# Text stage: distances over widths by two wide broadcast instructions, one-hot characters by one instruction

### What does this kernel compute?

```python
amps = emb[byte_sequence]
onehot = jnp.transpose(jax.nn.one_hot(byte_sequence, 64), (0, 2, 1))
h = gelu(_conv1d(onehot, w1, b1, 3))
h = gelu(_conv1d(h, w2, b2, 2))
amps = amps * sigmoid(_conv1d(h, w3, b3, 1))[:, 0, :, None]
lp = locality_shapes[byte_sequence]
center = byte_pos[None, :] + lp[..., 0] * 0.05
xd = continuous_positions[:, None, :] - center[..., None]
for s in range(4):
    width = abs(lp[..., 1]) * multiscale_widths[s] + 1e-05
    z = xd / width[..., None]
    basis = exp(-0.5 * z * z) * cos(phase[..., None] + TWO_PI * z)
    basis_total += basis * (amp_scale[..., None] * scale_weights[s] ** 2)
semantic_field = einsum('bsp,bsd->bpd', basis_total, amps)
```

### What does the change do?

The distance from the centre is written once for 128 x 512 elements to a new tile `away`, and z is its product with the reciprocal widths, over 128 x 2048 elements, with both operands broadcast. Positions are free for the next load after the first of the two. The characters are loaded by two transfers, one for each half of the partitions and a column apart, into a tile of 129 columns whose unused column holds -1; one instruction over all partitions compares them. The semaphore of the one-hot tile counts one for each step instead of two.

```diff
-        ids = sb("ids", [P, FOUR, TXT_T], I32)
+        IDS_W = TXT_T + 1
+        ids = sb("ids", [P, FOUR, IDS_W], I32)
+        away = sb("away", [P, FOUR, TXT_T])
...
-                    wait(sp, s["onehot_done"], 2 * i)
-                    sp.dma_start(ids[:, :, :].rearrange("p b t -> p (b t)"),
-                                 n.in_ids[0, bass.ds(i * 512, 512)].partition_broadcast(P)).then_inc(s["ids_in"], 16)
-                    wait(sp, s["z_done"], i - 1)
+                    wait(sp, s["onehot_done"], i)
+                    for half in range(2):
+                        sp.dma_start(ids[C * half:C * half + C, :, 1 - half:1 - half + TXT_T],
+                                     n.in_ids[0, bass.ds(i * 512, 512)].partition_broadcast(C).rearrange("p (b t) -> p b t", b=FOUR)).then_inc(s["ids_in"], 16)
+                    wait(sp, s["away_done"], i - 1)
...
-                        pe.wait_ge(s["onehot_done"], 2 * i + 4)
+                        pe.wait_ge(s["onehot_done"], i + 2)
...
-                        for b in range(FOUR):
-                            for k in range(SC):
-                                last = V.tensor_scalar(z[:, k, b, :], pos[:, v, b, :], center[:, v, b:b + 1], inv_w[:, v, b, k:k + 1],
-                                                       ALU.subtract, ALU.mult)
-                        last.then_inc(s["z_done"], 1)
+                        V.tensor_tensor(away[:, :, :], pos[:, v, :, :], center[:, v, :].unsqueeze(2).broadcast_to([P, FOUR, TXT_T]),
+                                        ALU.subtract).then_inc(s["away_done"], 1)
+                        dve.wait_ge(s["away_done"], i)
+                        V.tensor_tensor(z[:, :, :, :], away[:, :, :].unsqueeze(1).broadcast_to([P, SC, FOUR, TXT_T]),
+                                        inv_w[:, v, :, :].rearrange("p b k -> p k b").unsqueeze(3).broadcast_to([P, SC, FOUR, TXT_T]),
+                                        ALU.mult).then_inc(s["z_done"], 1)
...
-                        dve.wait_ge(s["ids_in"], 16 * (i + 2))
+                        dve.wait_ge(s["ids_in"], 32 * (i + 2))
...
-                        for half in range(2):
-                            V.tensor_scalar(onehot[C * half:C * half + C, :, 3 - half:3 - half + TXT_T], ids[C * half:C * half + C, :, :],
-                                            K("vocab")[C * half:C * half + C, :], None, ALU.is_equal).then_inc(s["onehot_done"], 1)
+                        V.tensor_scalar(onehot[:, :, 2:2 + IDS_W], ids[:, :, :], K("vocab"), None, ALU.is_equal).then_inc(s["onehot_done"], 1)
...
+                for half in range(2):
+                    G.memset(ids[C * half:C * half + C, :, TXT_T * half:TXT_T * half + 1], -1).then_inc(s["ids_edged"], 1)
+                pool.wait_ge(s["ids_edged"], 2)
```

More of the change, by code:

```diff
@@ L390, in text @@
         names = ("parts_hi parts_mid parts_done ids_in onehot_done c1_ready gelu1_done c2_ready gelu2_done ctx_ready emb_ready "
-                 "gates_done loc_done gates_eased factor_done amps_done width_made width_eased shift_made params_done z_done "
-                 "clamped squared bell_done rounded frac_done wave_done packet_done field_ready field_copied zeroed")
+                 "gates_done loc_done gates_eased factor_done amps_done width_made width_eased shift_made params_done away_done z_done "
+                 "clamped squared bell_done rounded frac_done wave_done packet_done field_ready field_copied zeroed ids_edged")
         s = {name: ctx.enter_context(nc.semaphore("t_" + name)) for name in names.split()}
@@ L578, in body @@
                     if pre:
-                        dve.wait_ge(s["ids_in"], 16 * (i + 2))
+                        dve.wait_ge(s["ids_in"], 32 * (i + 2))
                         wait(dve, s["emb_ready"], i + 1)
                         if isinstance(i, int) and i < 0:
+                            dve.wait_ge(s["ids_edged"], 2)
                             dve.wait_ge(s["zeroed"], 1)
-                        for half in range(2):
-                            V.tensor_scalar(onehot[C * half:C * half + C, :, 3 - half:3 - half + TXT_T], ids[C * half:C * half + C, :, :],
-                                            K("vocab")[C * half:C * half + C, :], None, ALU.is_equal).then_inc(s["onehot_done"], 1)
+                        V.tensor_scalar(onehot[:, :, 2:2 + IDS_W], ids[:, :, :], K("vocab"), None, ALU.is_equal).then_inc(s["onehot_done"], 1)
                     if old:
```

### What does the profiler show before the change?

The page is one execution under the profiler, slowest core; times in us unless marked ns, Lnnn a source line. Parts: engine busy times, 40 slices in busy tenths (PEclk is TensorE's granted clock), DMA queues, the critical chain, the costliest instruction groups (busy, mean ns, idle before and its releaser), DMA issues. The chain is left out here.

```text
span 1987.4 us, 42323 instructions
## 1 busy us (share of the span) xinstructions
PE 1662.9 (84%) x12394; PEld 998.8 (50%) x12395; DVE 1515.6 (76%) x4238; ACT 1136.3 (57%) x1868; POOL 1086.9 (55%) x1260
## 2 busy tenths in 40 slices
PE   4887858899998999989578888889872899999997
PEld 2555532222222222222256666667651788888886
DVE  5999948999999999999337777777761666666664
ACT  2888855666666666665366666666640444444443
POOL 0000036766766667675104666666665577777776
PEclk9888869999999999999699999999975999999999
DMA  7565711323223232230200000000001222222221
GB/s 168 129 138 115 225 52 43 128 86 111 101 86 125 84 116 95 89 123 1 43 1 9 30 29 27 30 28 28 28 31 42 65 65 62 67 69 71 69 59 31
DMA packets 117628, 143.97 MB, mean 72 GB/s; under 512 B 16462, under 2 KB 103361, under 8 KB 113296
## 3 DMA queue, kind: packets, MB, share of 16 engines
q1 hardware_dynamic: 101136, 123.34, 21.7%
q0 software_dynamic: 16384, 19.37, 3.1%
HBM read 101.70 MB, written 45.09 MB: 74 GB/s over the span
## 5 line engine op out<-in xcount | busy, mean ns | idle before, releaser
L1785 POOL DMA_INDIRECT out_h<-y,x_rows x320 | 314.5, 983 | 140.0 <-issue 93.6
L1010 POOL TENSOR_TENSOR tree<-xs 128x1024 f32<-128x1024 f32 x64 | 151.4, 2366 | 255.4 <-POOLq L75 252.8
L1730 ACT ACTIVATE act<-p_h 128x512 f32<-128x512 f32 x160 | 95.5, 597 | 248.2 <-PE p_h L1688 248.2
L867 ACT ACTIVATE w_wide<-p_w 128x1024 f32<-128x1024 f32 x128 | 131.2, 1025 | 180.2 <-PE p_w L752 178.4
L1530 POOL DMA_INDIRECT pages<-rows,place_i x192 | 194.4, 1013 | 67.7 <-issue 66.8
L1762 DVE SCALAR_TENSOR_TENSOR hid<-p_h,x_rows,act 128x128 f32<-128x128 f32 x640 | 180.2, 344 | 36.3 <-ACT act L1730 31.3
L1712 PE MATMUL p_y<-w,hid_t 128*128 x1280 | 176.8, 279 | 21.1 <-issue 19.2
L1688 PE MATMUL p_h<-w,xt 128*128 x1280 | 168.5, 273 | 12.5 <-DVE hid L1762 9.2
L1712 PEld LDWEIGHTS p_y<-w,hid_t 128*128 128x128 f32 x1280 | 155.2, 190 | 39.4 <-issue 39.2
L741 PE MATMUL p_kv<-xs,wk 64*64 64x512 f32 x1024 | 140.4, 619 | 35.7 <-DVE qk L953 34.5
L938 DVE TENSOR_TENSOR w_wide<-p_kv,w_wide 128x1024 f32<-128x1024 f32 x128 | 153.1, 1216 | 18.9 <-PE p_kv L741 17.7
(11 more groups left out here) (289 smaller groups left out, 4061.0 us busy)
## 6 DMA issues: line engine op xcount, KB each, us to landing
xs<-in_x SPq DMA_DIRECT2D x32, 2048.0 KB, 8.1
pages<-pad SPq DMA_DIRECT2D x16, 1320.0 KB, 9.3
x_rows<-pages SPq DMA_DIRECT2D x160, 132.0 KB
out_h<-y,x_rows POOLq DMA_INDIRECT x320, 2.2
ids<-in_ids SPq DMA_DIRECT2D x16, 256.0 KB, 5.2
pos<-in_pos SPq DMA_DIRECT2D x16, 256.0 KB, 3.3
pages<-rows,place_i POOLq DMA_INDIRECT x192, 2.3
raw<-in_w SPq DMA_DIRECT2D x4, 512.0 KB, 9.2
```

Source lines behind the costliest of these rows:

```text
L867: A(w_wide[:, 2 * both:2 * both + 2, smp, :], p_w[:, :].rearrange("p (k x) -> p k x", k=2), ACT.Copy).then_inc(s["wide_copied"], 1)
L1010: G.tensor_tensor(tree1[:, :].rearrange("p (y rowx) -> p y rowx", rowx=128), halves[:, rows, 0, :], halves[:, rows, 1, :], ALU.add).then_i ...
L1785: nc.gpsimd.indirect_dma_start(out=out_rows, out_offset=bass.IndirectOffsetOnAxis(ap=rows[:, uo, j, ROW_NO:ROW_NO + 1], axis=0), in_=y[:, ...
```

### What were the times without the change?

| | |
|---|---|
| median of 3 executions | 1990.18 us (1988.25 to 1991.18) |
| profiled execution | 1989.68 us, span 1987.4 us |
| TensorE busy | 1662.9 us (84%) |
| VectorE busy | 1515.6 us (76%) |
| ScalarE busy | 1136.3 us (57%) |
| GpSimd busy | 1086.9 us (55%) |
| mean granted clock of TensorE | 0.941 of full speed |
| first `xs` work of the windows stage | 275.89 us after the span's start |

### What happened to the run time?

New time over old: 0.9864, so faster.

| | before | after |
|---|---|---|
| median | 1989.22 us (1987.36 to 1991.18, 4 runs) | 1962.58 us (1959.89 to 1963.39, 4 runs) |
| profiled execution, its span | 1989.68 us, 1987.4 us | 1961.91 us, 1958.6 us |
| VectorE busy | 1515.6 us | 1486.2 us |
| mean granted clock of TensorE | 0.941 | 0.948 |
| windows stage begins | 275.89 us | 252.04 us |

The ratio is 0.9864 with a 95% interval of 0.9847 to 0.9881: the kernel is 26.6 us faster. The boundary of the text stage comes 23.85 us earlier. VectorE's first instruction of the stage starts at 21.49 us before and at 22.04 us after, and in five further profiles of changed kernels at 21.39 to 21.54 us; so 0.55 us of delay in the profile after come from ahead of the change, and the stage itself is 24.4 us shorter.

A forecast was written before the change was run, and what follows sets the result against it. VectorE was taken to set the text stage's pace: 16 x 1.65 = 26.4 us saved, less 1 us for the start and about 1.4 us for TensorE, gives 1990.2 - 24 = 1966 us, 8 times in 10 between 1961 and 1974.

The forecast's parts named there:

- VectorE sets the pace, and the other two have about 2 us of slack in a step: Text stage: VectorE's instructions stand end to end; ScalarE and TensorE wait about 1.9 to 2.2 us in each step.
- The idle 0.34 us: Text stage: of the 14.43 us from one group of distances to the next, VectorE idles only 0.34 us.
- z costs 1.15 us less a step: Text stage: two wide instructions and a wait take 3.03 us, replacing 16 short ones of 4.18 us a step.
- The one-hot costs 0.50 us less a step: Text stage: one instruction over 128 partitions takes about 0.50 us, replacing two over 64 that take 1.00 us.
- 1 us off for the start: Start of text stage: VectorE waits for characters arriving in two loads of shorter pieces, reducing the gain by 1 us.
- 1.4 us off for steps in which TensorE runs at half clock: Text stage: in such steps TensorE's 2 us slack is nearly used up, reducing the gain by about 1.4 us.
- Nothing given back later: After the text stage: later stages keep their work, so nothing of the gain should be lost there.
- The way to a slower kernel: Wide multiplication: repeated operand read at half speed, z costs 5.1 us, kernel about 1997 us; chance of slower 0.03.

### Why the time fell, and where the prediction was right and wrong

The change replaced, in each of the 16 steps of the text stage, 16 short VectorE instructions for z by two wide ones, and two one-hot instructions on half the partitions by one on all of them. The main cause of the gain is that VectorE's instruction sequence, which sets the step, became 1.81 us shorter. The step fell from 14.43 to 12.62 us, 1.18 of it in z and 0.63 in the one-hot. 16 x 1.81 = 29.0 us; 5.1 us of that was lost again to longer waits for characters in the first steps, which leaves 23.9, and the text stage ended 23.85 us earlier in the profiled pair. The medians moved 26.6 us, from 1989.2 to 1962.6.

- **VectorE sets the pace, and the other two have about 2 us of slack in a step: right for VectorE and ScalarE, argued for TensorE.** In the kernel after the change, with the subtraction made once more in each step, the step grew by 0.59 us and the kernel by 9.2 us. ScalarE's wait for z shrank from 31.2 to 11.8 us over the stage and stayed a wait. TensorE's wait of 31.7 us before the context product, which the prediction took for slack behind VectorE, ends at ScalarE's GELU and fell to 25.2 us only; what bears the point out is that VectorE, 1.81 us shorter a step, never had to wait for TensorE. The idle 0.34 us that the prediction put in the step lies just ahead of it, before 135.32 us.
- **z costs 1.15 us less a step: right.** It was 1.18. The wide product takes 2.292 us (forecast 2.29) and the subtraction 0.684 (forecast 0.69). With only the z part changed, the step was 13.25 us and the kernel 16.1 us faster. The wide product takes 1.9 times as long as a float clamp of the same size (1.227 us). The gain comes all the same from the 16 starts saved: the same 2048 elements in sixteen one-source instructions took 4.18 us, 0.26 us each, against 1.227 us for the clamp that covers them in one. The Trainium skill, "VectorE: DVE Perf Modes", section "The perf-mode tier table (the rule you actually need)", gives 1227 ns for a float `tensor_scalar` and 2293 ns for a float `tensor_tensor` of 2048 elements; this trace agrees with both.
- **The one-hot costs 0.50 us less a step: right in kind, small by 0.13.** One instruction on 128 partitions takes 0.485 us, as long as one on 64 did, and the next began 0.40 us after its start, where the pair on the two halves had kept 1.03. With only that part changed the step was 13.79 us and the kernel 8.35 us faster.
- **1 us off for the start: wrong, and the largest miss in the sum.** VectorE's waits for characters rose from 8.5 to 13.6 us, by 5.1. The prediction blamed the shorter pieces of the loads. With 2 KB pieces in place of 512 bytes, and still two loads, the waits were 12.8 us, so the pieces weren't it. With the padding of the first two steps issued later they were 0.8 us, so the waits last only while that padding is in flight. What lengthened them lies in both parts of the change. With the two wide z instructions alone, and the old loads, they were 11.1 us: VectorE came 1.27 us sooner to the third load, and that load landed 1.4 us later, because the positions come free sooner and the next load of positions and 1.3 MB of padding started 3.5 us sooner. With the one-hot part alone they were 11.8 us. There two loads stand where one stood, and issuing the pair of the second step took 2.91 us against 0.90; that this is the reason is not tested.
- **1.4 us off for steps in which TensorE runs at half clock: not seen.** The size of this term was worked out from no row. In the steps after the change VectorE has no wait for TensorE. Only when the early padding was moved as well did such waits show, 5.3 us in the first steps and 1.6 us at 61 us.
- **Nothing given back later: as far as the runs show.** From the windows stage to the end, seven profiled executions, of seven kernels with the same work there, took 1706.5 to 1716.8 us. Before it was 1711.5 and after 1706.6, so the 4.9 us between this pair lie inside that spread. What of the medians' 26.6 us is more than the stage's 23.85 stays open.
- **The way to a slower kernel, an operand that repeats one number read at half speed: not so.** The product with a repeated factor took 2292 ns, the same as an instruction of that size with two plain tensor inputs (2293 ns).

That the end of the text stage came where it was forecast, 23.85 us earlier against 24, is luck in part, because the misses cancelled: the steps saved 2.6 us more (16 x 0.16), the waits took 4.1 us more than the 1 us allowed, and the 1.4 us for TensorE wasn't needed. The median, 1962.6 us against 1966 forecast, lies lower by what came behind that boundary, and for that the runs show no cause; the spread of the later stages is wide enough for it.

### What carries over to other kernels?

Where one engine's instructions stand end to end, measure an exchange from start to start: sixteen narrow instructions of 0.26 us each were worth merging even into a form that takes 1.9 times as long per element. Then ask what the faster engine will release: a buffer that came free sooner let another load and 1.3 MB of bulk stores start 3.5 us earlier, on top of a small load that the next step needed, and that one landed 1.4 us later. Removing such a wait uncovers the next one: with 12.8 us of waiting for characters gone, 6.9 us of waiting for TensorE came up, and the stage ended 5.6 us earlier.

### What did the runs show of the hardware?

- A float product of 128 x 2048 with both operands broadcast, one along the scales and one a single number repeated over 128 columns, took 2.29 us in all 16 steps, as long as `scalar_tensor_tensor` with plain operands.
- The one-hot comparison took 484 ns on 64 partitions and 512 columns and 483 ns on 128 partitions and 516 columns: half the partitions cost as much as all. Two in a row on separate halves took 1.03 us to the next instruction's start, one on all partitions took 0.40.
- Four times as many runs of a quarter of the length made no difference that the waits could show (13.6 us with 512 bytes, 12.8 with 2 KB), while the padding of the first two steps in flight made 12.8 us of difference (13.6 against 0.8). The pair of loads landed 3.0 to 3.2 us after its issue without that padding and 7.5 to 8.5 us with it.
